# Two stacked cross-attention layers on one core: x and the output projection split at 128 channels, values and Gram blocks made for several batches in one visit, longer rings, a new written-out order

## The edit

x lies in `xa` (its first 128 channels, all batches) and `xb` (the last 32 channels: four pairs of batches side by side on 128 partitions, two groups). q multiplies `xa` by 128 rows of weights and `xb` by a stationary that is zero but for the 32 rows of its pair (`wqb`). y makes 128 output channels in one accumulation of two matmuls; the other 32 channels of eight batches are made together in a new stage `yr`, at g = 7, 15, 23, 29 and 31. For that zt, z and wz get longer rings. vk makes three batches in one visit (layer 1: four), three of these visits during the start. Probabilities and weights have rings of 8 and 7 chunks. `warm` is six matmuls whose result nobody reads, ahead of st of batch 1. SP loads layer 1's weights (now ten DMAs) ahead of its first `kd`, `late0` is 25 DMAs, stacked keys of both layers share one tile, and stores take two batches at a time, as two DMAs, those of the 32 channels apart. Five small loads go to ACT's queue. All order tables are new. POOL clears pads at the start.

```diff
+def rest_of_x(xT, group):
+    return xT[128 - HC:HC, 1, ROWS // 2 * group:ROWS // 2 * (group + 1)].rearrange("c (s n) -> s c n", s=4)
...
-    ("mt", 0): (-0.4828, -0.3448), ("vk", 0): (-0.2414, 0.2069), ("st", 0): (-0.2069, 0.1724),
+    ("mt", 0): (-0.461, -0.3042), ("vk", 0): (1.7766, None), ("vk", 1): (-2.8866, None),
...
+W_RING = 7
+VALUES = [range(b, min(b + 3, B)) for b in range(0, B, 3)] + [range(b, b + 4) for b in range(0, B, 4)]
+V_L0 = (B + 2) // 3
+V_RING = 9
+P_RING = 8
+WZ_RING = 10
+REST_AT = (7, 15, 23, 29, 31)
+REST_PAIRS = ((0, 4), (0, 4), (0, 4), (0, 3), (3, 4))
+LATE = 25
+LATE1 = 10
...
             def load_layer1(g, _):
-                sp.dma_start(wq[1][:, :, :], WQ[1]).then_inc(late1_in, 16)
-                sp.dma_start(wo1[:, :, :], WO1).then_inc(late1_in, 16)
+                sp.wait_ge(wqb_zeroed[1], 1)
+                load_wq(1, late1_in)
+                for part in range(4):
+                    rows = slice(REST * part, REST * part + REST)
+                    sp.dma_start(wqb[1][rows, part, :], WQ[1, 128 - HC:HC, 1]).then_inc(late1_in, 16)
...
             def stack_keys(g, _):
                 slot = g // 2 % 2
                 need(sp, st_ps, 5 * (g // 2 * 2 - 2))
+                if g in (B, B + 2):
+                    static_rows(1, slot, 1, rows1_in[slot])
...
+            def warm(g, n):
+                pe.wait_ge(w_in, 16)
+                bank = claim_bank(pe, "warm", g, n)
+                nc.tensor.matmul(ps[:, bank, 0:S], cst[:, C_ONE:C_ONE + 128], cst[:, 0:S], start=True, stop=True)
...
-                accumulate(ps[0:HC, bank, :], [(wq[lay][:, h, half * HC:(half + 1) * HC], x[:, h, rows])
-                                               for h in range(2)], q_ps)
+                pair, cols = g % B // 2, slice(half * HC, (half + 1) * HC)
+                accumulate(ps[0:HC, bank, :], [(wqa[lay][:, cols], xa[:, 2 * S * pair:2 * S * pair + 2 * S]),
+                                               (wqb[lay][:, pair % 4, cols], xb[:, pair // 4, :])], q_ps)
...
-            def vk(g, _):
+            def vk(g, n):
...
+                for i, own in enumerate(VALUES[n]):
+                    text = [ca[:, e, own * T:(own + 1) * T] for e in range(KE)]
...
             def project_out(g, bank, lo, hi):
-                for mh in range(2):
-                    cols = slice(mh * HC, (mh + 1) * HC)
-                    if g // B == 0:
-                        ops = [(wo0[:, cols], zt[:, 0, lo:hi]), (wz[:, g % 2, cols], zt[0:Z1, 1, lo:hi])]
-                    else:
-                        ops = [(wo1[:, h, cols], zt[0:HC, h, lo:hi]) for h in range(2)]
-                    accumulate(ps[0:HC, bank, mh * S + lo:mh * S + hi], ops, y_ps if mh else None)
+                first = wz[:, g % WZ_RING, 0:128] if g // B == 0 else wz1[:, 0:128]
+                accumulate(ps[:, bank, lo:hi], [(wo[g // B][:, 0:128], zt[:, 1, g % G8, lo:hi]),
+                                                (first, zt[:, 0, g % G8, lo:hi])], y_ps)
+            def yr(g, _):
+                n = REST_AT.index(g)
+                pe.wait_ge(zt_sb, g + (2 if g == LAST else 1))
...
+                for part in parts:
+                    nc.tensor.matmul(ps[REST * part:REST * (part + 1), bank, :], wo[g // B][:, 128:C],
+                                     zt[:, 1, 2 * part:2 * part + 2, :], start=True, stop=False, skip_group_check=True)
+                for b2 in range(2):
+                    for part in parts:
+                        b = 2 * part + b2
+                        first = wz[:, (g - 7 + b) % WZ_RING, 128:C] if g < B else wz1[:, 128:C]
+                        last = nc.tensor.matmul(ps[REST * part:REST * (part + 1), bank, b2 * S:(b2 + 1) * S], first,
+                                                zt[:, 0, b, :], start=False, stop=(b2 == 1), skip_group_check=True)
+                last.then_inc(yr_ps, 1)
...
             def exp(g, c):
                 if c == 0:
                     need(act, core_done, g - 1)
+                elif c == 3:
+                    need(act, out6_ps, g)
...
             def add_out(g, bank, lo, hi):
-                for mh in range(2):
-                    last = nc.vector.scalar_tensor_tensor(x[:, mh, rows], ps[0:HC, bank, mh * S + lo:mh * S + hi],
-                                                          bo[:, g // B, mh:mh + 1], x[:, mh, rows], ALU.add, ALU.add)
+                nc.vector.scalar_tensor_tensor(xa[:, rows], ps[:, bank, lo:hi], boa[:, g // B:g // B + 1], xa[:, rows],
+                                               ALU.add, ALU.add).then_inc(y_sb, 1)
```

More of the change, by code:

```diff
@@ L142 @@
 SP_AT = {
[3 rows of a table removed]
+    ("xd", 0): (-8.844, None), ("qd", 0): (-2.1487, 9.8514), ("kd", 0): (-1.5649, 9.7377),
+    ("mtd", 0): (-0.6013, 11.8709), ("late0", 0): (-5.3576, None), ("late1", 0): (-6.612, None),
+    ("outd", 0): (None, 9.8554), ("outd2", 0): (None, 13.2363), ("outr", 0): (None, 12.0955)}
 FILL_BANK = (
[4 rows of a table removed]
-MOVED = {
[4 rows of a table removed]
[L156 to L161, removed]
[3 rows of a table added]
+     ("warm", 0): 1, ("warm", 1): 1, ("warm", 2): 0, ("warm", 3): 0, ("warm", 4): 1, ("warm", 5): 0},
@@ L162 @@
 BY_BLOCK = ("kh", "km", "kmask", "kr", "kl", "kd")
 AT = {"PE": PE_AT, "ACT": ACT_AT, "DVE": DVE_AT, "POOL": POOL_AT, "SP": SP_AT}
[L164 removed]
+BANK_MOVED = {("vk", 1, 0): 7, ("warm", 1, 0): 1, ("sc", 4, 0): 1, ("warm", 4, 0): 0, ("mt", 0, 1): 1, ("ot", 0, 0): 1,
[5 rows of a table added]
 SECOND_HALF, LAST = ("zt2", "ztev2", "y2", "ysb2", "outd2"), N_G - 1
[L166 removed]
+ONCE = ("late0", "late1", "setup", "iplen", "keys1", "warm", "vk", "gram", "vprep")
@@ L181, in runs @@
         return g in range(2, B, 2)
+    if what in ("yr", "yrsb", "outr"):
+        return g in REST_AT and (what != "outr" or g >= B)
+    if what == "outd":
+        return g >= B and (g % 2 == 1 or g == LAST - 1)
     if what in SPLITS:
@@ L223, in bank_users, with consumed_of @@
     return plan
+def consumed_of(f):
+    what, g, k = f
+    if what == "pv":
+        return "ot2_sb", g + 1
+    if what == "u":
+        return "w_done", 5 * g + k + 1
+    if what == "q":
+        return "q_r", g + 1
+    if what == "ot":
+        return "z_made", 2 * g + k + 1
+    if what == "sc":
+        return "red_done", 6 * g + (6 if k == 4 else k + 1)
+    if what == "vk":
+        return "values_made", k + 1
+    if what == "yr":
+        return "yr_sb", REST_AT.index(g) + 1
+    return {"mt": "mt_sb", "zt": "zt_sb", "vw": "wz_made", "y": "y_sb"}[what], g + 1
 def xattn_kernel(nc, xT, ctxT, ctx0, ctx1, side, WQ, WK, WKIP, WV, WVIP, WO0, WREM, WOP, WO1, BO,
@@ L343, in claim_bank @@
             bank, before = plan[what, g, k]
-            for made, count in [wait for f in before for wait in consumed(f)]:
-                pe.wait_ge(made, count)
+            for made, count in [consumed_of(f) for f in before if f[0] != "warm"]:
+                pe.wait_ge(consumers[made], count)
             return bank
@@ L444, in load_late @@
-                sp.dma_start(bo[:, :, :], BO).then_inc(late_in, 16)
+                for slot in range(H):
+                    head = HEADS0[slot]
+                    j, b, first = head // 4, head % 4 // 2, 1 - head % 2
+                    if slot < 4:
+                        at = ZV + slot * D
+                        sp.dma_start(wz[at:at + D], heads_of(j, b, first).unsqueeze(1).broadcast_to([D, WZ_RING, C])
+                                     ).then_inc(late_in, 16)
+                    else:
+                        at = (slot - 4) * D
+                        sp.dma_start(wo[0][at:at + D, :], heads_of(j, b, first)).then_inc(late_in, 16)
@@ L451, in store2, with store_rest @@
             def store2(g, _):
-                c = ROWS - 128
                 sp.wait_ge(y_sb, g + 2)
-                sp.dma_start(outT[:, :, bass.ds(c, 128)], x[:, :, bass.ds(c, 128)]).then_inc(out_done, 16)
+                store_main(ROWS - 128, 128)
+            def store_rest(g, _):
+                n = REST_AT.index(g)
+                sp.wait_ge(yr_sb, n + 1)
+                for part in range(*REST_PAIRS[n]):
+                    pair = 4 * ((g - B) // G8) + part
+                    sp.dma_start(outT[128 - HC:HC, 1, 2 * S * pair:2 * S * pair + 2 * S],
+                                 xb[REST * part:REST * (part + 1), pair // 4, :]).then_inc(out_done, 16)
@@ L767, in _ @@
                 act.dma_start(ca[:, :, cols], ctxT[:, :, cols]).then_inc(c_in[n], 16)
+                if n == 0:
+                    act.dma_start(xb[:, 0, :], rest_of_x(xT, 0)).then_inc(xb_in[0], 16)
+                    act.wait_ge(wqb_zeroed[0], 1)
+                    for part in range(4):
+                        rows = slice(REST * part, REST * part + REST)
+                        act.dma_start(wqb[0][rows, part, :], WQ[0, 128 - HC:HC, 1]).then_inc(x_in[0], 16)
             def keep_keys(layer, n, first):
```

480 lines of the change are left out of this document (297 added, 183 removed), and 86 rows, old and new, of tables (BANK_MOVED, FILL_BANK, MOVED, PE_AT).

## The computation

```python
# layer 0: text = the first 60 tokens, ip = the last 4
q = heads(x @ W_q);  k_t = heads(text @ W_k);  v_t = heads(text @ W_v)
probs_t = softmax(q k_t^T * 8**-0.5)
text_out = probs_t v_t
qsem = l2norm(probs_t @ text)                      # per head, 256 features
fused = q k_ip^T * 8**-0.5 + 0.5 * qsem @ l2norm(ip)^T
ip_out = (softmax(fused) * spatial_mask) v_ip
x = x + (text_out + ip_out) @ W_out + b_out
# layer 1: all 64 tokens are text, nothing is left for ip
x = x + softmax(q k^T * 8**-0.5) v @ Wo^T + bo
```

## Where the time went without the edit

| | |
|---|---|
| time, median of 3 runs | 462.74 us (458.98, 462.74, 464.75) |
| span of the profiled execution | 459.9 us; the page gives no device time of its own for it, so the span stands beside the runs: 2.8 us under their median |
| PE, DVE, ACT, POOL busy | 423.6, 305.8, 230.2, 185.3 us |
| mean granted TensorE clock | 0.968 |

### One profiled run, no edit

One profiled execution on the slowest core, in us unless ns is written; L12 is line 12 of the kernel. 1 busy time (PEld: TensorE's weight loads), 2 busy tenths in 40 slices (PEclk: granted clock), 3 DMA queues, 4 the chain that ended last, 5 costly groups with the idle time before them and its releaser, 6 DMA issues.

```text
span 459.9 us, 13617 instructions
## 1 busy us (share of the span) xinstructions
PE 423.6 (92%) x5196; PEld 248.5 (54%) x5196; DVE 305.8 (67%) x877; ACT 230.2 (50%) x515; POOL 185.3 (40%) x473
## 2 busy tenths in 40 slices
PE   8979788999999999999999994989999999999996
PEld 3424344555555555555555552555665656656664
DVE  1544556788778767877787672666776677867743
ACT  1623435544554455445554552355666675665552
POOL 0011026556664674566546653565422122311000
PEclk9985979999999999999999998899999999999998
DMA  8561725308225054080160017251643716537043
GB/s 213 108 96 45 96 47 99 66 16 127 58 58 82 28 99 64 8 126 6 47 90 1 5 40 95 57 77 46 90 93 49 123 52 85 102 47 120 3 135 96
DMA packets 27339, 33.31 MB, mean 72 GB/s; under 512 B 4648, under 2 KB 17804, under 8 KB 27276
## 3 DMA queue, kind: packets, MB, share of 16 engines
q1 hardware_dynamic: 26732, 31.40, 38.4%
q10 hardware_dynamic: 544, 1.05, 1.0%
HBM read 5.56 MB, written 2.62 MB: 18 GB/s over the span
## 4 chain that ended last, share of the span: by engine, by line
PE 61%; DVE 20%; DMA 7%; SPq 5%; issue 4%; POOL 2%; ACT 1%; DVEq 0%; POOLq 0%
PE ps L489 24%; PE ps L630 8%; DVE mx L965 8%; PE ps L558 6%; PE ps L586 6%; DVE wt L934 5%; DMA qs<-qp 5%; PE ps L664 4%; PE ps L733 3%; SPq L464 2%; PE ps L684 2%; SPq L473 2%; PE ps L714 2%; DVE ipraw L964 1%; DMA qs<-mt 1%
## 5 line engine op out<-in xcount | busy, mean ns | idle before, releaser
L853 ACT ACTIVATE pt<-ps 128x512 f32<-128x512 f32 x160 | 93.1, 596 | 52.0 <-PE ps L586 48.7
L965 DVE TENSOR_REDUCE mx<-ps 128x8 f32<-128x480 f32 (+3 forms) x192 | 105.8, 579 | 7.5 <-PE ps L558 7.2
L630 PE MATMUL ps<-pt,gram 64*32 64x256 f32 x1280 | 89.2, 396 | 0.2 <-ACT pt L853 0.2
L636 PE MATMUL ps<-pt,vb 64*32 64x256 f32 x640 | 87.9, 396 | 0.0
L605 PE MATMUL ps<-wt,cst 64*32 64x256 f32 x640 | 87.2, 392 | 0.4 <-issue 0.2
L558 PE MATMUL ps<-ks,qs 96*128 96x128 bf16 x640 | 60.4, 227 | 10.6 <-DMA qs<-qp 7.1
L489 PE MATMUL ps<-x,wq 80*80 80x512 f32 x128 | 62.6, 614 | 0.8 <-DVE mx L965 0.7
L558 PEld LDWEIGHTS ps<-ks,qs 96*128 96x128 bf16 x640 | 42.2, 100 | 39.0 <-issue 18.4
L586 PE MATMUL ps<-qs,ks 101*128 101x256 bf16 x320 | 60.2, 279 | 2.9 <-DMA qs<-mt 2.5
L934 DVE TENSOR_TENSOR wt<-ps,pt 128x512 f32<-128x512 f32 x80 | 54.1, 676 | 12.8 <-PE ps L630 12.8
L394 POOL TENSOR_TENSOR qp<-qr,qp 80x512 bf16<-80x512 f32 x28 | 32.4, 1156 | 57.2 <-ACT qp L838 57.2
(11 more groups left out here) (105 smaller groups left out, 717.1 us busy)
## 6 DMA issues: line engine op xcount, KB each, us to landing
qs<-qp SPq DMA_DIRECT2D x96, 160.0 KB, 5.4
ks<-kp SPq DMA_DIRECT2D x96, 80.0 KB, 2.7
x<-in_xT SPq DMA_DIRECT2D x8, 320.0 KB, 3.8
out_T<-x SPq DMA_DIRECT2D x15, 160.0 KB, 2.7
ca<-in_ctxT ACTq DMA_DIRECT2D x2, 512.0 KB, 7.1
qs<-mt SPq DMA_DIRECT2D x32, 20.0 KB
wk<-in_WK SPq DMA_DIRECT2D x2, 160.0 KB, 3.8
wv<-in_WV SPq DMA_DIRECT2D x2, 160.0 KB, 6.2
```

Source lines behind the costliest of these rows:

```text
L630: last = nc.tensor.matmul(ps[T * hh + 32 * m:T * hh + 32 * m + 32, bank, sub * S:(sub + 1) * S], gram[keys_of(hh), r, 32 * m:32 * m + 32], ...
L636: nc.tensor.matmul(region(pair, hh), vb[0][keys_of(hh), r, v0 + VW_COLS * sub:v0 + VW_COLS * (sub + 1)], pt[keys_of(hh), r, pair, :], star ...
L853: nc.scalar.activation(pt[:, g % 2, 2 * c:2 * c + 2, :].rearrange("p a b -> p (a b)"), ps[:, 2 + (g + c) % 2, :], ACT.Exp, scale=SCALE).th ...
L965: nc.vector.tensor_reduce(mx[:, tile, p0:p0 + np_, :], o[:, :, :, 0:nt], AX_X, ALU.max).then_inc(red_done, 1)
```

## Measured

Change in run time: -3.8%.

The changed kernel takes **444.85 us** (443.75 to 446.83, 4 runs; the kernel before beside it 461.61), a ratio of 0.962 [0.957, 0.968]. The forecast was 438, its range 423 to 455. In the profiled executions the span went from 459.9 to 441.9: 18.0 us less, where the sum had 24.7.

The account below looks back on a forecast made before the run. PE was taken to bound both layers' steady parts, layer 1 having 0.65 us a pair before the stack does. Terms -10.3, -5.0, 0, -3.4, -5.0, -1.0 sum to -24.7: span 435.2, with 2.8 added 438 us, range 423 to 455.

Parts of the forecast that it names:

- Layer 0: Layer 0's steady stretch, 86.4 to 271.5: net -10.3 us, with its 8.5 us of idle time left as they were.
- The start: Stretch from 0 to 86.4 us: net -5.0 us, from -11 to +4.
- -2.5 for the clock: In the start: warm fills the wait for mtd; at most 3.5 us back from the clock, -2.5 taken.
- +0.4 for traffic: In the start: cost of ten loads issued ahead of the first kd, up to 6 us without cover; +0.4 taken.
- Ahead of layer 1: Stretch 271.5 to 285.7: its wait ends with the stack, not PE's work; 0, within 2 us either way.
- Layer 1: Layer 1's five pairs, 332.2 to 426.2: -5.0 us, between -3.2 and -8.4, the queries' stack limiting the gain.
- bound of -3.2: Smallest gain in layer 1's five pairs, if the stack's 14.8 plus 3.49 us sets a pace of 18.3.
- rival B: Layer 1: maxima queue behind the keys, st waits some 1.5 us more a pair; +10.5, 449 us; chance 0.20.
- The end: Last stretch: PE's list is shorter but SP has 28 stores to issue; -1.0 us, from -3 to +2.
- A: Rival: PE stays filled, layer 0's idle closes, PE bounds layer 1, the start regains its clock; 421 us; chance 0.17.
- C: Rival: maxima land behind the whole stack, st waits once a pair in both layers; 481 at 2.7 a pair; chance 0.06.
- D: Rival: yr's matmuls do not run side by side; +22 us, 460 us; chance 0.04.

Follow-up runs that it names:

- e4: Changed kernel with only mt of batch 15 (and its mtev on ACT) moved back behind ot of batch 13; 447.01 us, ratio 0.966.
- e6: e5 with layer 1's ten loads (late1) moved behind qd of batch 7 on SP; 446.86 us, ratio 0.965.
- e10: e7 with late1 behind mtd(5), third pair's x ahead of qd(3), other x loads behind mtd(2), two warm matmuls; 437.92 us, ratio 0.947.
- e12: e10 with the loads of the fifth pair's x and of xb's second half behind mtd of batch 3; 434.06 us, ratio 0.935.
- e7: e6 with q of batches 2 and 3 ahead of the first scores, second pair's x loaded early, qd(3) behind mtd(0), other visits at st(0)'s wait; 444.67 us.
- e5: e3 with ql of batch 1 ahead of kl of the second pair on DVE; 447.64 us, ratio 0.967.
- e9: Changed kernel with only layer 1's ten loads (late1) moved behind mtd of batch 5; 443.50 us, ratio 0.963.
- e8: Changed kernel with four query transfers a pair instead of six from layer 1's third pair on, only the time being read; 442.46 us, ratio 0.954.
- e11: e8 with the maxima of the even batches 20 to 28 also ahead of the keys; 450.77 us, ratio 0.978.
- e2: Changed kernel with the first three vk visits moved later: vk(0) behind batch 0's last scores, vk(1) and vk(2) behind q of batch 2; 448.39 us.
- e3: Changed kernel with the edits of e1 and e2 together; 445.66 us, ratio 0.962.
- e1: Changed kernel with the order around setup on PE, ACT and DVE put back as in the kernel before; 445.24 us, ratio 0.961.

## Afterwards

### Why the prediction was right and wrong

*The costs held.* y 0.87 (0.91 saved, 0.95 measured), yr 1.86 (1.9), a layer-0 batch without visits 13.85 (13.9). A layer-0 visit of three is 1.68 at full clock where I took 1.7; the 1.6 by the drain rule of the Trainium skill (TensorEngine Tiling (Array Packing), Key Properties) was a little low, and no row shows a drain by itself. PE's work in layer 0 fell by 12.2, not 10.3.

*Layer 0.* "The new order could close all of them or open as much": it opened 4.3 us of idle time. So -7.95. By e4, 0.9 of these are the price of the early mt(15); where the others come from was not tried.

*The start is where the prediction failed*, and in two terms. Cut at PE's own marks (the profile of e4, at full clock, in brackets):

| part of the start | forecast | measured, after less before |
|---|---|---|
| to the first scores | +3.8 | 34.42 - 28.33 = +6.1 (+5.1) |
| from there to q of batch 3 | -4.2 | 14.51 - 17.59 = -3.1 (-4.4) |
| from there to q of batch 6 | -4.6 | 39.12 - 40.30 = -1.2 (-1.3) |

The larger miss is the last, the -2.5 for the clock that `warm` gives back and the -2.1 for vk of batch 2. The way from q(3) to st of batch 1 is a chain of the queries' stack and `mtd` behind it, 13.04 us before and 13.57 after, and 13.55 in e4 and e6; the prediction saw this for vk of batch 1, for which it counted nothing, but it counted the clock of the whole stretch, which does not set that chain. Only behind st(1) does the clock show, 10.78 us to q(5) where it was 12.05. From q(5) to q(6) it is 14.77 where it was 15.21: vk and its wait are gone, but PE is busy as long (13.2 us in 244 records, 13.1 in 228), as the new order has other stages there. e10 and e12, which take q(3) out of that chain, get st(1) 7.1 and 6.2 us earlier than 60.0; e7 takes its wait away too, but puts one for x in its place.

The other miss is ahead of the first scores: "ten loads ahead of the first `kd`, at 0.6 each 6 us, lie before the keys are ready". Their issues do, but with them in the queue the stack lands 3.5 us later (e5 against e6), where I took +0.4 for traffic. And I left `setup` out of the moved steps, whose order holds the queries too (e9). The visits were hidden by the stack's lateness, as said, so that their +3.4 and the stack's lateness are one cost, not two.

*Ahead of layer 1.* That the wait ends with the stack was right, so was that PE's work does not matter. But mt(15)'s move was put down as one rd; it moves all that SP has queued behind mtd(15). e4 gives 3.7 of the 4.4 us back; the rest was not tried.

*Layer 1.* -3.75 between the named ends; PE's share, -8.5, was forecast as -8.4. (The bound of -3.2 is worked out from pairs of 18.94; from the 94.0 of the earlier trace rows five pairs of 18.3 give -2.5.) The limit was named too narrowly: the queries' stack, 14.8 us by the earlier trace rows, is one of two waits, the maxima behind the keys (rival B's mechanism, at 0.4 a pair and not 1.5) the other, and e8 and e11 show them changing places. *The end*, -0.25, is within its bounds. A, C and D did not occur.

*The signs.* y, yr, the layer-0 batch and layer-1 batches near 9.0 came as named. PE waited for stacked queries 1.1 us in five pairs, not 1 to 2 a pair; its idle time ahead of layer 1 was 3.1 us, not 5 to 7; the clock from 34 to 49 was 0.88, not full. And st did wait on `mtd` in layer 1's steady batches (1.9 us in three waits), which was named as a sign of being wrong.

The sum was 6.7 us too low; the start alone is 6.65 of that, and the other stretches' misses cancel, which is luck: the 4.4 us ahead of layer 1 were not forecast.

### What to carry to other kernels

A load that is issued in an idle queue is not free if something urgent follows it in that queue: here 420 KB ahead of a stack cost 3.5 us at the first scores, and nothing behind a `mtd` with a gap of 13 us. Before a better clock or less work is counted as time, ask whether the stretch ends with PE or with a chain of transfers: from q(3) to st(1) it took 13.0 to 13.6 us whatever PE did. When a step is moved, look at what the queue holds behind it, for gain as for loss. Where causes hide one another, undoing one shows nothing: undo all, then one at a time.

### What was not expected of the hardware

In the runs in which PE is idle 4.0 to 4.3 us ahead of the first scores (e2, e3, e5) the granted clock from 34 to 50 was 0.79 to 0.86, so partly at the level of 1.2 GHz. With visits in that wait it was 1.00 in four runs (e4, e8, e9, e11), but 0.89 in after and 0.79 in e1; with a wait of 1.2 and no visits (e6) 1.00. Whether filling the wait holds the clock up these runs don't settle.

A 20 KB row transfer landed 2.5 to 2.9 us after its issue in layer 1 with four queries a pair (e8's chain of waits: 388.27 to 390.78), and 7.1 us after it behind q(3)'s 960 KB (after: 55.32 to 62.45).
